# Local transformer: first inverse root in PSUM, value product ahead of the scores

## The edit

The exp and the square of ScalarE write two strips of 20 columns in PSUM bank 5, behind the scores of four heads, in place of SBUF. `measure` and `refine` take one of their two operands from there; their results still go to SBUF. As the matmuls of the scores write the same bank, they first wait for `refine` of the step. In TensorE's order the value product of unit i-3 now comes before the scores of unit i-2, and no longer at the end of the step.

```diff
--- before.py
+++ after.py
@@ -648,6 +648,7 @@
     PT = ps[0:KEYS, 6, :].rearrange("p (n q) -> p n q", n=4)
     V, CT, OUT, WIDE = ps[:, 2, :], ps[:, 2, :], ps[:, 4, 4 * KEYS:4 * KEYS + P], ps[:, 3, :]
     WIDE_CHUNKS = ps[:, 3, 0:3 * P].rearrange("p (c t) -> p c t", c=3)
+    first_root, first_square = (ps[:, 5, 4 * KEYS + 32 * n:4 * KEYS + 32 * n + 20] for n in range(2))
     cen, sq, normal = (m.slab(8)[:, P * n:P * n + P] for n in range(3))
     hidden = m.slab(8)[:, 512:512 + 3 * P].rearrange("p (c t) -> p c t", c=3)
     MAX_STEPS = 2
@@ -802,6 +803,9 @@
 
                 if begun(i - 6) >= 2:
                     pe.wait_ge(resid_done, begun(i - 6) // 2)
+
+                if i in event_of:
+                    pe.wait_ge(root_step, roots_until(i, 2))
                 for n in range(GROUPED):
                     c, h = n // 2, n % 2
                     for k in range(2):
@@ -918,6 +922,8 @@
                 beside.reach(reached[i][2])
                 if (u := unit_at(i - 4)) is not None:
                     turn_probs(i, u, 1)
+                if (u := unit_at(i - 3)) is not None:
+                    values(i, u)
                 if (u := unit_at(i - 2)) is not None:
                     score(i, u)
                 beside.reach(reached[i][3])
@@ -925,8 +931,6 @@
                     spread(i, f)
                 if (f := forward_at(i, 0)) is not None:
                     centre(f)
-                if (u := unit_at(i - 3)) is not None:
-                    values(i, u)
             beside.finish()
 
         @block.scalar
@@ -948,9 +952,9 @@
                 act.wait_ge(logged, 3 * e + 1)
                 nc.scalar.activation(logs[:, at], logs[:, at], ACT.Ln, bias=m.tiny[:, 3:4]).then_inc(logged, 1)
                 act.wait_ge(logged, 3 * e + 2)
-                nc.scalar.activation(root[:, at], logs[:, at], ACT.Exp, scale=-0.5).then_inc(logged, 1)
+                nc.scalar.activation(first_root[:, at], logs[:, at], ACT.Exp, scale=-0.5).then_inc(logged, 1)
                 act.wait_ge(logged, 3 * e + 3)
-                nc.scalar.activation(logs[:, at], root[:, at], ACT.Square).then_inc(rooted, 1)
+                nc.scalar.activation(first_square[:, at], first_root[:, at], ACT.Square).then_inc(rooted, 1)
 
             def copy_queries(u):
                 act.wait_ge(qT_product, u + 1)
@@ -1076,13 +1080,13 @@
             def measure(i):
                 at = columns(i)
                 dve.wait_ge(rooted, event_of[i] + 1)
-                nc.vector.scalar_tensor_tensor(out=grown[:, at], in0=sums[:, at], scalar=LEAST, in1=logs[:, at],
+                nc.vector.scalar_tensor_tensor(out=grown[:, at], in0=sums[:, at], scalar=LEAST, in1=first_square[:, at],
                                                op0=ALU.max, op1=ALU.mult).then_inc(root_step, 1)
 
             def refine(i):
                 at = columns(i)
                 dve.wait_ge(root_step, roots_until(i, 1))
-                nc.vector.scalar_tensor_tensor(out=root[:, at], in0=grown[:, at], scalar=-3.0 / LIFT, in1=root[:, at],
+                nc.vector.scalar_tensor_tensor(out=root[:, at], in0=grown[:, at], scalar=-3.0 / LIFT, in1=first_root[:, at],
                                                op0=ALU.add, op1=ALU.mult).then_inc(root_step, 1)
 
             def normalise(i, u, side):
```

## What the kernel has to compute

```python
def l2norm(t):
    return t / jnp.maximum(jnp.linalg.norm(t, axis=-1, keepdims=True), 1e-12)
...
def attn_layer(x, Wqkv, qs, ksc, Wo):
    q, k, v = jnp.split(x @ Wqkv, 3, -1)
    ...
    q = l2norm(q) * qs
    k = l2norm(k) * ksc
    ...
    out = local_attention(q, k, v)
    return out @ Wo
...
def ffn_layer(x, g, bln, W1, b1, W2, b2):
    mu = x.mean(-1, keepdims=True)
    var = ((x - mu) ** 2).mean(-1, keepdims=True)
    xn = (x - mu) / jnp.sqrt(var + 1e-05) * g + bln
    a, gate = jnp.split(xn @ W1 + b1, 2, -1)
    return a * jax.nn.gelu(gate, approximate=False) @ W2 + b2
...
for i in range(6):
    x = attn_layer(shift_tokens(x), ...) + x
    x = ffn_layer(shift_tokens(x), ...) + x
```

## Where the time went without the edit

| what | value |
|---|---|
| median of 3 runs | 1331.02 us (1329.95 to 1365.5) |
| the profiled execution: its time, its span | 1328.69 us, 1326.9 us |
| busy over the span: PE, DVE, ACT, POOL | 75%, 72%, 55%, 48% |
| busy in 350 to 450 us: PE, DVE, ACT, POOL | 78.45, 80.76, 68.41, 50.85 us |
| granted TensorE clock in 350 to 450 us | 0.95 of full speed |
| L1079 (`measure`) in 150 to 790 us, forms of 16, 1 and 17 columns | 21.0 us x30, 5.4 us x13, 3.7 us x10 |
| L1085 (`refine`) in the same stretch, 16, 1 and 17 columns | 19.3 us x30, 7.7 us x13, 4.8 us x10 |
| L794 (value product), one matmul of 512 columns, two for each unit | about 625 ns |
| L953 (square of the first root), 16 columns | 216 ns |

### Profiler output for the unedited kernel

The page is one execution under the profiler, slowest core; times in us unless marked ns, Lnnn a source line. Parts: engine busy times, 40 slices in busy tenths (PEclk is TensorE's granted clock), DMA queues, the critical chain, the costliest instruction groups (busy, mean ns, idle before and its releaser), DMA issues. The chain is left out here.

```text
span 1326.9 us, 22178 instructions; the slowest of 8 cores (1311.7 to 1326.9 us)
## 1 busy us (share of the span) xinstructions
PE 989.6 (75%) x7374; PEld 636.1 (48%) x7374; DVE 955.7 (72%) x2260; ACT 731.7 (55%) x1955; POOL 633.6 (48%) x507
## 2 busy tenths in 40 slices
PE   5367785788778888777887876877777765798765
PEld 2134564566555546455665664333434333645443
DVE  4558968986895898789779843799999996132112
ACT  1237674675767687557667853555555554234222
POOL 0445734663662576356356510388878886000000
PEclk9678997998998999789999985666655665667777
DMA  5013110311031031103101105000000000000000
GB/s 148 0 42 100 37 43 0 118 38 43 23 103 55 1 117 46 33 11 102 55 13 33 37 25 199 6 1 1 1 1 1 1 1 0 1 1 0 0 0 4
DMA packets 15807, 47.88 MB, mean 36 GB/s; under 512 B 2768, under 2 KB 3280, under 8 KB 14672
## 3 DMA queue, kind: packets, MB, share of 16 engines
q1 hardware_dynamic: 15696, 46.48, 11.2%
HBM read 28.25 MB, written 0.13 MB: 21 GB/s over the span
## 5 line engine op out<-in xcount | busy, mean ns | idle before, releaser
L1214 POOL TENSOR_TENSOR slabs<-slabs 128x384 f32<-128x384 f32 x96 | 93.4, 994 | 198.8 <-DVE slabs L1040 198.7
L2163 POOL TENSOR_SCALAR slabs<-slabs 128x512 f32<-128x512 f32 x64 | 126.0, 1969 | 70.7 <-DVE slabs L2132 70.7
L981 ACT ACTIVATE slabs<-slabs 128x96 f32<-128x96 f32 x384 | 138.0, 361 | 14.2 <-DVE slabs L1115 13.9
L93 POOL TENSOR_TENSOR slabs<-slabs,constants 128x4 f32<-128x4 f32 (+3 forms) x22 | 19.9, 904 | 256.9 <-DVE slabs L2806 114.1
L1227 POOL TENSOR_TENSOR slabs<-slabs 128x512 f32<-128x512 f32 x96 | 122.1, 1301 | 19.9 <-DVE slabs L1093 11.9
L1227 POOL TENSOR_TENSOR slabs<-slabs,weights 128x512 f32<-128x512 f32 x96 | 122.9, 1308 | 14.8 <-DVE slabs L1101 14.8
L1974 PE MATMUL psum<-constants,slabs 128*128 128x128 f32 x288 | 71.1, 397 | 77.7 <-POOL slabs L2166 75.0
L1974 PEld LDWEIGHTS psum<-constants,slabs 128*128 128x128 f32 x288 | 46.9, 199 | 115.1 <-POOL slabs L2166 106.9
L2132 DVE MAX8 slabs<-annex 128x8 f32<-128x272 f32 x256 | 99.9, 434 | 0.0
L939 ACT ACTIVATE slabs<-psum 128x512 f32<-128x512 f32 x96 | 55.6, 593 | 55.7 <-PE psum L767 55.6
L2166 POOL TENSOR_TENSOR slabs<-slabs 128x512 f32<-128x512 f32 x64 | 81.3, 1270 | 5.3
(11 more groups left out here) (459 smaller groups left out, 2578.4 us busy)
## 6 DMA issues: line engine op xcount, KB each, us to landing
slabs<-slabs SPq DMA_DIRECT2D x48, 192.0 KB, 2.5
slabs<-F1A SPq DMA_DIRECT2D x3, 2176.0 KB, 11.6
annex<-F1A SPq DMA_DIRECT2D x3, 2176.0 KB, 11.5
slabs<-slabs SPq DMA_DIRECT2D x48, 128.0 KB, 2.5
slabs<-S SPq DMA_DIRECT2D x4, 645.0 KB, 10.9
slabs<-slabs SPq DMA_DIRECT2D x36, 64.0 KB, 2.1
weights<-M SPq DMA_DIRECT2D x1, 2048.0 KB, 13.4
slabs<-F1F SPq DMA_DIRECT2D x3, 580.5 KB, 4.0
```

Of the source, the lines that this page charges most:

```text
L981: last = nc.scalar.activation(probs[u % 2][n // 4][:, n % 4, :], masked[:, n, :], ACT.Exp, bias=shifts[:, n:n + 1], accum_out=denom[:, n:n ...
L1214: nc.gpsimd.tensor_tensor(own, own, scale, ALU.mult).then_inc(probs_ready, 1)
L2163: nc.gpsimd.tensor_scalar(kept[n % 2], scores[slot], tops[:, slot, TOPK - 1:TOPK], None, ALU.is_ge).then_inc(kept_ready, 1)
```

## On the chip

Run time went down by 1.5%.

The changed kernel takes 1311.18 us, the median of 4 runs (1305.24 to 1329.14), against 1331.18 us (4 runs, 1329.95 to 1365.5) for the kernel before. The ratio is 0.9848, with a 95% interval of 0.9814 to 0.9882: faster by 20 us, 1.5 per cent. The highest run of each kernel, in which the cores of one die showed a lower clock, is left out of the ratio.

What follows compares the result with a forecast made beforehand. The prediction took VectorE to bound most steps of the local transformer. From 1331 us it took off 26 us of VectorE's freed time and added 1 us for the new wait: 1306 us, with 1289 to 1328 us holding 8 times in 10.

Steps and rivals of the forecast that it cites:

- VectorE bounds most steps: Local transformer, steps of about ten microseconds: VectorE nearly gapless from maxima to next reciprocal; 22.9 us idle waiting for exponentials.
- 43 us of VectorE's time is removed: `measure` and `refine`: 61.9 us for 53 events would fall to 19 us for 106 operations, removing 43 us.
- The mechanism: In `measure` and `refine`, the excess time was read as two SBUF operands waiting for GpSimd's SBUF access.
- the price of one operation: `measure` or `refine` with one operand in PSUM: about 0.18 us each, against 701 and 642 ns in 16-column form.
- 60 per cent of it, 26 us, reaches the end: Of VectorE's 43 us, 26 us shortens the kernel; exponential waits and more meetings with GpSimd's run take the rest.
- the new wait and the order together cost 1 us: Scores on TensorE start after the value product and `refine`; 1 us given back, as slack mostly covers this.
- The earlier value copy on ScalarE: ScalarE's value copy starts earlier, as the value product goes ahead of the scores; no size given.
- The slack behind the scores: Scores ended at 367.47 and were read at 371.14: 3.7 us that mostly covers their later start.
- TensorE held at the scores delays the recurrent network: Its matmuls start about 1 us later in 53 events, VectorE's saving becomes waiting: about 1360 us; slower by over 2%: 0.06.

## Afterwards

### Why the gain came, and where the rest of it went

**The main cause.** `measure` and `refine`, the two VectorE operations on at most 17 columns that correct the first inverse root, had both of their tensor operands in SBUF, and waited there for GpSimd's running instruction: their 124 executions took 72.8 us, and take 20.1 us with one operand in PSUM. With the PSUM strips and their wait alone, and the value product in its old place, the kernel took 1309.8 us against 1330.6 before (ratio 0.9856, interval 0.9818 to 0.9894), which is the whole gain of the change (0.9848) within the intervals. Two extra operations of the same size put into each event (one computation of inverse roots) of the changed kernel cost 36 us more with both operands in SBUF (1348.0 us) than with one in PSUM (1312.1 us), and in the step that was read both SBUF ones end 0.03 us after a GpSimd instruction does. The Trainium skill states this rule (SBUF — State Buffer, Who interferes with whom): a VectorE instruction with two SBUF inputs contends with a GpSimd instruction that reads SBUF, one with at most one SBUF input does not, outside the 2-port modes. The trace agrees: 142 to 175 ns with one SBUF operand, 149 to 1292 ns with two.

**That VectorE bounds most steps.** Right in the main, but not "nearly without a gap": in the stage before, VectorE was idle for 141.8 of 727.9 us, and only 27.2 us of that was for the exponentials; most of the rest was for TensorE. Its busy time did reach the end where nothing but the place of an operand was changed: between the two kernels with extra operations it differs by 34.8 us, and the ends of the stage by 35.8 us (medians of the cores). TensorE's clock differs between them as well (0.89 to 0.91 against 0.91 to 0.93).

**That 43 us of VectorE's time is removed.** The mechanism and the price of one operation were right (0.18 us expected, 0.16 measured). The sum counted 53 of the 62 events, those from 150 to 790 us; over all of them 52.7 us are removed. That VectorE's whole busy time fell by 43.1 us is a coincidence: 9.6 us came back in other operations, which the prediction had meant to cover by its share of 60 per cent.

**That 60 per cent of it, 26 us, reaches the end.** With the order and its wait taken as nearly free, as the prediction took them, this term was too large. On the slowest core the stage became 19.4 us shorter, 37 per cent of 52.7 us. The account of the stage: 52.7 us of `measure` and `refine` removed; 9.6 us given back; and 23.7 us turned into idle time. Of the 9.6 us, 6.5 are in the rope's addition, which has two SBUF operands and, by its longer durations, meets GpSimd at work more often. Before and then changed, 77 to 800 us:

```profile
L1101 DVE TENSOR_TENSOR slabs<-slabs 128x512 f32<-128x512 f32 x96 | 76.7, 799 | 0.2 <-POOL slabs L1227 0.2
```
```profile
L1105 DVE TENSOR_TENSOR slabs<-slabs 128x512 f32<-128x512 f32 x96 | 83.2, 867 | 1.9 <-POOL slabs L1231 1.9
```

One of these took 1.55 us in the changed kernel, where the least is 0.68 us, with a GpSimd instruction running from 460.04 to 461.32:

```profile
460.04 1.28 POOL L1735 TENSOR_TENSOR slabs<-slabs 128x512 f32<-128x512 f32 x1
...
460.32 1.55 DVE L1105 TENSOR_TENSOR slabs<-slabs 128x512 f32<-128x512 f32 x1
```

The idle time is spread over waits of VectorE for TensorE and ScalarE: for the products ahead of the context's copy 3.0 us more, of the residual 4.3, of the forward layer's gate, gated product and last sum 1.1, 2.9 and 1.8, of the norm's spread 7.7, for the exponentials 2.3. None of them is most of it; the 7.7 us come from the order, which puts the spread's matmul behind both the scores and the value product (2.9 us of this wait with the strips in the old order, 9.9 with the new one). A part may be TensorE's clock: on this core the granted clock in the stage fell from 0.93 to 0.91 and TensorE's busy time rose from 572.0 to 578.3 us, and of the 8 cores of the changed kernel those with 0.92 ended the stage at 780.8 to 783.8 us, those with 0.91 at 785.5 to 787.5 us. The two were not separated.

**That the new wait and the order together cost 1 us.** Not borne out where it could be measured, and the prediction did not see this cost. With the roots left in SBUF the new order alone made the kernel slower, 1338.3 us against 1330.6 (ratio 1.0074, interval 1.0051 to 1.0097), while TensorE's granted clock in the stage, 0.92 to 0.93 over the cores before, was 0.90 to 0.92; with the wait as well it took 1342.7 us (1.0111, interval 1.0065 to 1.0156), 12 us above the kernel before. With the strips in place the wait cannot be left out. There TensorE waits 5.5 us in all for `refine` ahead of the scores in the new order and 25.9 us in the old one, in the gap into which the change puts the value product, and the time of the two orders is the same within the intervals. The earlier value copy on ScalarE took 15 us of its idle time away, and no gain from it is shown. The slack behind the scores held: VectorE's addition that reads them never waited for them (0.0 us of idle time ahead of it, before and after).

**That, on the other side, TensorE held at the scores delays the recurrent network.** This did not come about. The wait is 5.5 us over the stage, not 1 us in each of 53 events.

**The sum, and what in it was luck.** 1306 us was 5 us below the 1311.2 us measured. The runs allow a second way to split the gain. From the kernel with the new order and the wait but the roots in SBUF (1342.7 us), the strips alone take off 2.6 per cent, and the stage ends 33.5 us earlier (817.1 to 783.6 us, medians of the cores), for 34.2 us less busy time of VectorE. Split in this way the strips brought 33.5 us where the prediction had 26, and the order and the wait cost 14.0 us (803.1 to 817.1 us) where it had 1: two errors that mostly cancel. Starting from the old order, the strips with their wait bring 15.3 us of the stage and the order 4.2 us more. The runs settle the net of 20 us and its cause; how much of it belongs to VectorE's freed time and how much the order and the wait took back depends on which comes first, because they act on each other. That the sum came so close is in part luck.

### What to carry to other kernels

When a VectorE operation on a few columns shows a mean far above its least duration, look at where its operands lie and what GpSimd is doing: if both operands are in SBUF and its end coincides with the end of a GpSimd instruction, leave one of them in PSUM, most simply by letting ScalarE write it there. Use the distribution, not the mean, to find such cases, and expect the freed engine to hit its next two-operand SBUF instruction sooner: here 20 of the 52.7 us that were removed reached the end, what the new wait and the new order cost included. A PSUM strip in a bank that TensorE writes needs a wait; putting work that does not need that bank in front of it filled most of the gap here (25.9 us of TensorE's wait became 5.5), though no gain in time was shown for it. Judge an order together with the rest, as the same order cost 8 to 10 us without the strips.

### What the runs showed of the hardware that was not expected

ScalarE's small operations became shorter as they moved to PSUM: exp on 16 columns from 216 to 188 ns with the result in PSUM, the square from 216 to 168 ns with both sides there. The Trainium skill says so of the result (ScalarE: Activation LUTs, Step-by-step: what each stage is for: PSUM is the lower-latency port for a ScalarE destination), and the trace agrees. For VectorE a PSUM operand in place of an SBUF one cost nothing: the least duration is 143 ns against 149.

A two-operand SBUF operation waited only for the GpSimd instruction that was running, not for the run of four, which takes 4.95 us: one ended 0.03 us after the third product did, and the second one in the same step then ended 0.03 us after the fourth. The longest of all took 1.29 us, about one GpSimd product.
